# Softmax normalisation by block transposes, with a rewritten stage order, in an adaptive-layernorm transformer block

**Profile.** The page is one execution under the profiler, slowest core; times in us unless marked ns, Lnnn a source line. Parts: engine busy times, 40 slices in busy tenths (PEclk is TensorE's granted clock), DMA queues, the critical chain, the costliest instruction groups (busy, mean ns, idle before and its releaser), DMA issues.

```text
span 340.5 us, 4684 instructions
## 1 busy us (share of the span) xinstructions
PE 275.5 (81%) x1696; PEld 190.4 (56%) x1696; DVE 245.1 (72%) x443; ACT 127.3 (37%) x197; POOL 122.0 (36%) x94
## 2 busy tenths in 40 slices
PE   1689177687878799898799998988979898847894
PEld 0276025572125589776267788733658773436893
DVE  6226245999699999965999998269998717896222
ACT  1003010244762103298721143996201499420120
POOL 6006200636940234146604342474133045215303
PEclk9979859977599989999999999999978999977999
DMA  7992899735260000752201119310030000001001
GB/s 213 404 387 93 109 119 330 323 98 61 51 92 2 0 34 3 95 77 36 62 0 52 44 28 126 40 47 31 2 93 0 4 3 33 0 0 64 0 0 63
DMA packets 19358, 27.39 MB, mean 80 GB/s; under 512 B 3328, under 2 KB 12672, under 8 KB 18824
## 3 DMA queue, kind: packets, MB, share of 16 engines
q1 hardware_dynamic: 19336, 27.10, 33.4%
HBM read 16.92 MB, written 2.11 MB: 56 GB/s over the span
## 4 chain that ended last, share of the span: by engine, by line
DVE 35%; PE 25%; issue 19%; POOL 10%; DMA 5%; ACT 3%; SPq 2%; POOLq 0%; DVEq 0%
DVE z_sb L669 8%; PE gen_ps L859 8%; DVE mx L637 6%; PE gen_ps L757 4%; PE sc_ps L791 2%; DVE h_t L598 2%; DMA wmod_sb<-in_wmod 2%; DVE z_sb L671 2%; DVE o_sb L673 2%; DVE z_sb L664 2%; SPq L350 2%; DVE shuf L612 2%; DVE o_sb L666 2%; DVE o_lo L679 2%; PE sc_ps L787 2%
## 5 line engine op out<-in xcount | busy, mean ns | idle before, releaser
L859 PE MATMUL gen_ps<-h_t,wmod_sb 128*128 128x128 f32 x512 | 61.6, 281 | 2.4 <-issue 1.5
L859 PEld LDWEIGHTS gen_ps<-h_t,wmod_sb 128*128 128x128 f32 x512 | 60.4, 197 | 5.1 <-DVE a_t L707 2.8
L637 DVE TENSOR_REDUCE mx<-sc_ps 128x4 f32<-128x1024 f32 (+1 forms) x48 | 57.2, 1214 | 0.9 <-PE sc_ps L791 0.8
L491 ACT ACTIVATE probs<-sc_ps 128x1024 f32<-128x1024 f32 x48 | 46.2, 1022 | 11.7 <-PE sc_ps L816 9.8
L422 POOL TENSOR_SCALAR_AFFINE_SELECT probs<-probs 128x2048 f32<-128x2048 f32 x16 | 32.3, 2019 | 37.6 <-ACT probs L491 37.6
L787 PE MATMUL sc_ps<-mask_sb,ident_sb 128*128 128x256 bf16 (+1 forms) x96 | 31.4, 327 | 15.3 <-DVE mx L637 11.5
L408 POOL TENSOR_TENSOR raw<-raw,rope_sb 128x512 f32<-128x512 f32 (+1 forms) x12 | 15.1, 1258 | 53.6 <-DVE shuf L612 53.6
L757 PE MATMUL gen_ps<-h_t,wq_sb 128*128 128x256 f32 x128 | 30.7, 397 | 2.3 <-DVE h_t L598 2.3
L707 DVE SCALAR_TENSOR_TENSOR a_t<-gen_ps,b_sb,act_s 128x128 f32<-128x128 f32 x32 | 9.7, 345 | 29.6 <-ACT act_s L532 29.5
L532 ACT ACTIVATE act_s<-gen_ps,b_sb 128x128 f32<-128x128 f32 x32 | 10.0, 364 | 51.4 <-PE gen_ps L859 51.3
L838 PE MATMUL pv_ps<-probs,v 128*32 128x512 f32 x192 | 26.1, 639 | 3.1 <-DVE o_sb L666 1.5
(11 more groups left out here) (86 smaller groups left out, 499.3 us busy)
## 6 DMA issues: line engine op xcount, KB each, us to landing
wmod_sb<-in_wmod SPq DMA_DIRECT2D x12, 512.0 KB, 11.3
q_st<-pieces SPq DMA_DIRECT2D x24, 128.0 KB, 5.0
wmod_sb<-pieces SPq DMA_DIRECT2D x24, 128.0 KB, 4.4
x_sb<-in_x SPq DMA_DIRECT2D x4, 512.0 KB, 9.8
wmod_sb<-in_w SPq DMA_DIRECT2D x1, 2048.0 KB, 13.9
gate_sb<-gate_dram SPq DMA_DIRECT2D x8, 256.0 KB, 3.6
out<-x_sb SPq DMA_DIRECT2D x8, 256.0 KB, 2.0
k_st<-pieces SPq DMA_DIRECT2D x24, 64.0 KB, 2.9
```

Source lines behind the costliest of these rows:

```text
L491: nc.scalar.activation(probs[:, n % 3, j:j + 2], sc_ps[:, j:j + 2], ACT.Exp, scale=DH ** -0.5).then_inc(exp_done, 1)
L637: nc.vector.reduce_max(mx[:, qt, part * heads:(part + 1) * heads], sc_ps[:, 2 * (s % 2):2 * (s % 2) + 2].rearrange("p b n -> p (b n)").rea ...
L859: last = nc.tensor.matmul(bank[:, s * S + m * P:s * S + (m + 1) * P], w12_sb[:, k, col:col + P], h_t[1][:, k, t * P:(t + 1) * P], start=(k ...
```

**Starting point.**

| what | value |
|---|---|
| median of 3 runs | 342.18 us (341.47 to 344.88) |
| the profiled execution, span | 340.5 us |
| TensorE matmul busy | 275.5 us (81%) |
| VectorE busy | 245.1 us (72%) |
| ScalarE busy | 127.3 us (37%) |
| GpSimd busy | 122.0 us (36%) |
| chain that ended last | VectorE 35%, TensorE 25%, issue 19%, GpSimd 10%, DMA 5%, ScalarE 3% |

**Reference program.**

```python
NHQ, NHKV, HEAD_DIM = 32, 8, 16                      # x: (4, 256, 512)
mod = (_silu(L0_c) @ L0_wmod).reshape(4, 6, 1, -1)
sa, ca, ga, sb, cb, gb = (mod[:, i] for i in range(6))
ga = (2 * (ga >= 0) - 1) * jnp.maximum(jnp.abs(ga), 0.25)   # gb likewise
h = _layernorm(x) * (1 + ca) + sa
q, k, v = h @ Wq, h @ Wk, h @ Wv                     # heads, _rope on q and k
scores = jnp.where(causal, einsum('bkgqd,bkmd->bkgqm', qg, k) / sqrt(16), -inf)
x = x + ga * (softmax(scores) @ v) @ Wo
h = _layernorm(x) * (1 + cb) + sb
x1, x2 = jnp.split(einsum('bsk,mk->bsm', h, w12) + b12, 2, axis=-1)   # w12: (1024, 512)
x = x + gb * (einsum('bsm,nm->bsn', _silu(x1) * x2, w3) + b3)         # w3: (512, 512)
```

**Modification.** The values now stand in the first 16 columns and the ones in the last 16 for both halves. VectorE transposes each 32x32 block of `pv_ps[0]` (in `keep`, which moves from ScalarE to VectorE) and of `pv_ps[1]` (in `norm`) into `pv_t`. There each sum is one column, so one reciprocal reads 32 elements of a partition; a broadcast multiply packs both halves, and a third block transpose writes `o_sb`. `pv_ps[0]` and `pv_ps[1]` are free for the next tile once their transposes are done. The product of gate and `b3` is made once, in four rows, and comes with the gate by DMA in place of a GpSimd multiply in each batch. The three schedule texts (first, middle, last) are replaced by one explicit order of all stages; modulation stages and the `qk` stages of the next batch stand earlier in places (`mods.0.0` is first), and `up` and `down` at other places among `max`, `st` and `pv`.

```diff
--- before.py
+++ after.py
+NB = G * P // 32
...
+ORDER = """
+    mods.0.0 ln.1.0.0 ln.1.0.1 xn.1.0.0 xn.1.0.1 modt.0.0 tr.1.0.0 tr.1.0.1 qk.0.0 ln.1.1.0 qk.0.1 rot.0.0 low.0.0
+    split.0.0 rot.0.1 ln.1.1.1 qk.0.2 split.0.1 xn.1.1.0 mods.1.0 xn.1.1.1 low.0.1 rot.0.2 tr.1.1.0 split.0.2
+    low.0.2 tr.1.1.1 mods.2.0 qk.1.0 max.0.0 max.0.1 rot.1.0 wsplit.0 max.0.2 max.0.3 split.1.0 neg.0.0 max.0.4
+    ln.1.2.0 qk.1.1 max.0.5 rot.1.1 max.0.6 low.1.0 qk.1.2 mt.0.0 max.0.7 wsplit.1 max.0.8 max.0.9 max.0.10 xn.1.2.0
+    max.0.11 st.0.0 neg.0.1 modt.1.0 mt.0.1 ln.1.2.1 st.0.1 split.1.1 low.1.1 tr.1.2.0 st.0.2 rot.1.2 pv.0.0 low.1.2
+    st.0.3 keep.0.0 xn.1.2.1 pv.0.1 split.1.2 st.0.4 pv.0.2 norm.0.0 st.0.5 tr.1.2.1 pv.0.3 pv.0.4 keep.0.1
+    osplit.0.0 norm.0.1 pv.0.5 max.1.0 max.1.1 wo.0.0 osplit.0.1 max.1.2 ln.2.0.0 max.1.3 neg.1.0 qk.2.0 max.1.4
+    xn.2.0.0 max.1.5 qk.2.1 rot.2.0 wo.0.1 low.2.0 max.1.6 split.2.0 tr.2.0.0 max.1.7 ln.2.0.1 qk.2.2 rot.2.1 mt.1.0
+    max.1.8 low.2.1 max.1.9 xn.2.0.1 up.0.0.0 max.1.10 max.1.11 split.2.1 tr.2.0.1 ln.1.3.0 up.0.0.1 st.1.0 ln.1.3.1
+    neg.1.1 xn.1.3.0 up.0.1.0 mt.1.1 st.1.1 rot.2.2 pv.1.0 tr.1.3.0 asplit.0.0 xn.1.3.1 up.0.1.1 st.1.2 tr.1.3.1
+    keep.1.0 down.0.0 st.1.3 low.2.2 pv.1.1 split.2.2 norm.1.0 st.1.4 pv.1.2 osplit.1.0 st.1.5 pv.1.3 keep.1.1
...
+    up.2.0.1 st.3.0 mt.3.1 up.2.1.0 st.3.1 up.2.1.1 asplit.2.0 asplit.2.1 pv.3.0 st.3.2 keep.3.0 down.2.0 st.3.3
+    norm.3.0 pv.3.1 st.3.4 pv.3.2 keep.3.1 st.3.5 osplit.3.0 pv.3.3 norm.3.1 pv.3.4 pv.3.5 wo.3.0 osplit.3.1
+    ln.2.3.0 down.2.1 xn.2.3.0 wo.3.1 tr.2.3.0 ln.2.3.1 xn.2.3.1 up.3.0.0 tr.2.3.1 up.3.0.1 asplit.3.0 up.3.1.0
+    up.3.1.1 asplit.3.1 down.3.0 down.3.1
 """
...
-        z_sb = sb("z_sb", [P, G * P])
+            b3_rows = early.enter_context(nc.sbuf_tensor("b3_rows", [64, D], F32))
+
+        pv_t = sb("pv_t", [P, NH, NB, 32])
+        inv_z = sb("inv_z", [P, NH, NB])
         act_s = sb("act_s", [P, 2, 2, P])
         o_hi = sb("o_hi", [P, 2, G * P], F32R)
-        gate_sb = sb("gate_sb", [P, 2, D])
+        gate_sb = sb("gate_sb", [P, 3, D])
...
+                if branch == 0:
+                    sp.dma_start(gate_sb[:, 0], gate_dram[0, b].partition_broadcast(P)).then_inc(got_gate[0], 16)
+                else:
+                    sp.dma_start(gate_sb[:, 1:3], gate_dram[1:3, b].partition_broadcast(P)).then_inc(got_gate[1], 16)
...
-                    if t == 0:
-                        pool.wait_ge(got_gate[1], 16 * (b + 1))
-                        pool.wait_ge(got["b3"], 16)
-                        if b:
-                            pool.wait_ge(x2b_ready, NT * b)
-                        nc.gpsimd.tensor_tensor(gb3_sb[:], gate_sb[:, 1], b3_sb[:], ALU.mult).then_inc(gb3_ready, 1)
-                        pool.wait_ge(gb3_ready, b + 1)
+                    pool.wait_ge(got_gate[1], 16 * (b + 1))
                     pool.wait_ge(xn_ready, NTH[("xn", 2, b, t)] + 1)
-                    nc.gpsimd.tensor_tensor(x_sb[:, b, t], x_sb[:, b, t], gb3_sb[:], ALU.add).then_inc(x2b_ready, 1)
+                    nc.gpsimd.tensor_tensor(x_sb[:, b, t], x_sb[:, b, t], gate_sb[:, 2], ALU.add).then_inc(x2b_ready, 1)
                 elif e[0] == "qk":
...
-                            nc.scalar.copy(v1[:, b % 2, :, h, :, 16 * h:16 * h + 16], src[:, :, h]).then_inc(v_ready, 1)
+                            nc.scalar.copy(v1[:, b % 2, :, h, :, 0:DH], src[:, :, h]).then_inc(v_ready, 1)
...
-                elif e[0] == "keep":
-
-                    _, b, qt = e
-                    n = NTH[e]
-                    act.wait_ge(got["halves"], 16)
-                    act.wait_ge(pv_done, NU * b + LAST_PV[qt][0] + 1)
-                    if n == 0:
-                        act.wait_ge(gate_stored, 32)
-                    if n >= 2:
-                        act.wait_ge(gated_ready, ngated(("wo", *divmod(n - 2, NT))) + 1)
-                    nc.scalar.activation(o_sb[:, n % 2], pv_ps[0][:], ACT.Copy, scale=halves_sb[:, 0:1]).then_inc(kept, 1)
-                    if n:
-                        act.wait_ge(o_ready, 2 * n)
-                    nc.scalar.activation(z_sb[:], pv_ps[0][:], ACT.Copy, scale=halves_sb[:, 1:2]).then_inc(kept, 1)
...
+                    dve.wait_ge(gate_step, 4)
+                    dve.wait_ge(got["b3"], 16)
+                    nc.vector.tensor_tensor(b3_rows[32:32 + B, :], b3_rows[32:32 + B, :], g_rows[32:32 + B, :], ALU.mult).then_inc(gate_step, 1)
...
+                elif e[0] == "keep":
+
+                    _, b, qt = e
+                    n = NTH[e]
+                    dve.wait_ge(pv_done, NU * b + LAST_PV[qt][0] + 1)
+                    if n == 0:
+                        dve.wait_ge(gate_stored, 48)
+                    else:
+                        dve.wait_ge(o_ready, n)
+                    nc.vector.transpose(pv_t[:, 0].rearrange("p b r -> p (b r)"), pv_ps[0][:]).then_inc(turned, 1)
                 elif e[0] == "norm":
+
                     _, b, qt = e
                     n = NTH[e]
                     dve.wait_ge(pv_done, NU * b + LAST_PV[qt][1] + 1)
-                    dve.wait_ge(kept, 2 * n + 2)
-                    for c in range(2):
-
-                        w, k = slice(c * 2 * P, (c + 1) * 2 * P), 8 * n + 4 * c
-
-                        nc.vector.scalar_tensor_tensor(z_sb[:, w], pv_ps[1][:, w], halves_sb[:, 0:1], z_sb[:, w],
-                                                       ALU.mult, ALU.add).then_inc(norm_step, 1)
-                        nc.vector.scalar_tensor_tensor(o_sb[:, n % 2, w], pv_ps[1][:, w], halves_sb[:, 1:2], o_sb[:, n % 2, w],
-                                                       ALU.mult, ALU.add).then_inc(norm_step, 1)
-                        dve.wait_ge(norm_step, k + 1)
-                        nc.vector.reciprocal(z_sb[:, w], z_sb[:, w]).then_inc(norm_step, 1)
-                        dve.wait_ge(norm_step, k + 3)
-                        nc.vector.stream_shuffle(z_sb[:, w], z_sb[:, w], SWAP).then_inc(norm_step, 1)
-                        dve.wait_ge(norm_step, k + 4)
-                        nc.vector.tensor_tensor(o_sb[:, n % 2, w], o_sb[:, n % 2, w], z_sb[:, w], ALU.mult).then_inc(o_ready, 1)
+                    nc.vector.transpose(pv_t[:, 1].rearrange("p b r -> p (b r)"), pv_ps[1][:]).then_inc(turned, 1)
+                    dve.wait_ge(turned, 2 * n + 2)
+                    nc.vector.reciprocal(inv_z[:], pv_t[:, :, :, DH]).then_inc(norm_step, 1)
+                    dve.wait_ge(norm_step, 2 * n + 1)
+                    nc.vector.tensor_tensor(pv_t[:, 0].rearrange("p b (h d) -> p h b d", h=NH), pv_t[:, :, :, 0:DH],
+                                            inv_z[:].unsqueeze(3).to_broadcast([P, NH, NB, DH]), ALU.mult).then_inc(norm_step, 1)
+                    dve.wait_ge(norm_step, 2 * n + 2)
+                    if n >= 2:
+                        dve.wait_ge(gated_ready, ngated(("wo", *divmod(n - 2, NT))) + 1)
+                    nc.vector.transpose(o_sb[:, n % 2], pv_t[:, 0].rearrange("p b r -> p (b r)")).then_inc(o_ready, 1)
...
                     if first and before:
-
-                        if h == 0:
-                            pe.wait_ge(kept, 2 * before)
-                        else:
-                            pe.wait_ge(norm_step, 8 * before - 2)
+                        pe.wait_ge(turned, 2 * before - 1 + h)
```

More of the change, by code:

```diff
@@ new lines @@
+ORDER = """
[10 more added lines that the diff above has]
+    keep.1.0 down.0.0 st.1.3 low.2.2 pv.1.1 split.2.2 norm.1.0 st.1.4 pv.1.2 osplit.1.0 st.1.5 pv.1.3 keep.1.1
+    pv.1.4 pv.1.5 norm.1.1 max.2.0 wo.1.0 max.2.1 max.2.2 osplit.1.1 ln.2.1.0 asplit.0.1 max.2.3 max.2.4 qk.3.0
+    xn.2.1.0 wo.1.1 low.3.0 max.2.5 neg.2.0 rot.3.0 max.2.6 qk.3.1 max.2.7 max.2.8 mt.2.0 down.0.1 split.3.0
+    ln.2.1.1 max.2.9 tr.2.1.0 qk.3.2 rot.3.1 max.2.10 xn.2.1.1 up.1.0.0 split.3.1 max.2.11 neg.2.1 tr.2.1.1 low.3.1
+    up.1.0.1 st.2.0 asplit.1.0 mt.2.1 up.1.1.0 rot.3.2 up.1.1.1 st.2.1 down.1.0 st.2.2 pv.2.0 split.3.2 st.2.3
+    keep.2.0 norm.2.0 pv.2.1 low.3.2 st.2.4 osplit.2.0 keep.2.1 pv.2.2 st.2.5 pv.2.3 norm.2.1 pv.2.4 pv.2.5 max.3.0
+    osplit.2.1 max.3.1 wo.2.0 max.3.2 max.3.3 ln.2.2.0 max.3.4 max.3.5 wo.2.1 xn.2.2.0 max.3.6 tr.2.2.0 max.3.7
+    neg.3.0 asplit.1.1 ln.2.2.1 max.3.8 up.2.0.0 xn.2.2.1 down.1.1 mt.3.0 max.3.9 tr.2.2.1 max.3.10 max.3.11 neg.3.1
+    up.2.0.1 st.3.0 mt.3.1 up.2.1.0 st.3.1 up.2.1.1 asplit.2.0 asplit.2.1 pv.3.0 st.3.2 keep.3.0 down.2.0 st.3.3
+    norm.3.0 pv.3.1 st.3.4 pv.3.2 keep.3.1 st.3.5 osplit.3.0 pv.3.3 norm.3.1 pv.3.4 pv.3.5 wo.3.0 osplit.3.1
+    ln.2.3.0 down.2.1 xn.2.3.0 wo.3.1 tr.2.3.0 ln.2.3.1 xn.2.3.1 up.3.0.0 tr.2.3.1 up.3.0.1 asplit.3.0 up.3.1.0
+    up.3.1.1 asplit.3.1 down.3.0 down.3.1
@@ L77, with entry @@
 """
 def make_schedule():
[L82 to L93, removed]
+    def entry(word):
+        kind, *numbers = word.split(".")
+        return (kind, *(int(i) for i in numbers))
@@ L96 @@
```

(31 more changed lines are left out.)

**Outcome.** The kernel now needs 6.1% less time.

The changed kernel took 320.77 us (318.06 to 321.62, 4 runs) against 342.72 us for the kernel before beside it. The ratio is 0.9386, 95% interval 0.9339 to 0.9433: 22 us faster. The profiled execution has a span of 318.8 us against 340.5.

A forecast was written before the change was run, and what follows sets the result against it. The prediction took VectorE and TensorE to hold the kernel in turn. It summed 342.2 - 16 (60 to 300 us) - 5 (tail) - 3 (b3 and opening) = 318 us, with a range of 309 to 330 us.

The forecast's parts named there:

- The cost per tile: Normalisation of each query tile on VectorE: old half passes 7.1 us, new transposes, reciprocal and multiply 3.1 us, 4.0 us less.
- 32 us less VectorE work over the eight tiles: VectorE's normalisation over the whole run: 4.0 us less per tile, 32 us less work over eight tiles.
- TensorE's idle time as the cap and the source: 16 of 30 us, from 60 to 300 us: From 60 to 300 us: VectorE's gain is capped by TensorE's 30 us of idle time; 16 us of it expected.
- The tail, where both tiles of the last batch normalise almost bare, 5 us: End of the kernel: both tiles normalise almost bare there, so the shorter normalisation should give 5 us.
- b3 and the opening, 3 us, called a guess: One GpSimd multiply fewer in the last tiles and earlier modulation in the opening: perhaps 3 us more, a guess.
- The way to a slower kernel, 344 us: Transposes and strided multiply at twice the estimate, plus merged normalisation and order adding TensorE waits: 344 us; slower by over 1% 0.02.

**Why the prediction was right in its sum, with its largest term resting on idle time that was not the source.**

The main cause of the 22 us is the rebuilt normalisation on VectorE. With the old order of stages put back and only the new normalisation (and b3) left, the kernel took 324.2 us against 341.9 before: 17.6 of the 22 us. The new order without the new normalisation took 357.4 us, 15.5 us slower than the kernel before. In the last tile of the kernel before TensorE waited 4.4 us for VectorE's normalised output, 6.6 us over the run; with the whole new normalisation, in either order, none is left.

| normalisation | old order | new order |
|---|---|---|
| as before (ScalarE copies, merges, reciprocal of 2 x 256 columns) | 342 us | 357.4 us |
| block transposes, reciprocal of 512 columns | 334.4 us | 336.4 us |
| block transposes, reciprocal of 32 columns | 324.2 us | 320.8 us |

- **The cost per tile.** The prediction took 7.1 us for the old passes and 3.1 for the new ones. The new ones measured 3.28 us: three transposes of 0.707 to 0.717 us, a reciprocal of 0.354, a multiply of 0.790. The old ones, added up by the means of their groups, are 7.55 us: the multiply took 0.648 us on average, and the prediction used the 0.42 of the last tile. Close enough. The Trainium skill (VectorE: DVE Perf Modes, Rules for kernel authors) calls VectorE's transpose the fastest way to turn 32x32 blocks; no run here had another way to compare.
- **32 us less VectorE work over the eight tiles.** This term was too large. VectorE's busy time fell by 23.1 us, 245.1 to 222.0. With the old order kept and only the normalisation and b3 changed it fell by 27.9 us, which leaves 4.8 of the 9 us to the new order: other operations of VectorE last longer in it, the subtraction after the rotary embedding (`shuf`) 10.7 us over its 12 instructions instead of 7.4, the first rounded piece of the maxima 6.5 us instead of 4.8; with the old order they took 7.3 and 4.8. The other 4 us are in good part overlap: the old merges followed one another every 0.40 us though each is shown as 0.475 long, and all passes of the last tile took 6.85 us from start to end, not 7.1, so 3.6 us less per tile.
- **TensorE's idle time as the cap and the source: 16 of 30 us, from 60 to 300 us.** This is the step that missed, though its number came out. From the first to the last of the maxima (54.5 to 268.8 us) the kernel took 15.7 us less, but TensorE's idle time there fell by 3.6 us only, 26.2 to 22.6; 12.1 us are less busy time, by some 35 matmuls that the new order puts elsewhere and by a clock of 0.96 instead of 0.94. With the old order kept it was the same: 11.4 us less, 2.0 of them idle time. Over the whole run 13.9 us of idle time went, 5.9 of them ahead of the first maxima and 4.5 behind the last, and 7.8 us are shorter matmuls (275.5 to 267.7 us for the same 1696). The prediction had no term for the clock. What the clock gives back in time is less than 7.8 us: in the executions of the kernel before, 0.909 went with 344.1 us and 0.948 with 340.3, so the 0.028 between the two profiles is worth some 3 us, an estimate. The stretches differ too, since 60 to 300 us reaches 31 us past the last maxima, into what is counted as the tail below; that 16 and 15.7 agree is partly luck.
- **How a wait costs more than its length.** In the kernel before the 4.4 us wait in the last tile was followed by matmuls of 0.63 us instead of 0.40, at a granted clock of 0.50 until 308.5 us. After the change TensorE has no gap there and the clock stays at 1.00. That all of the clock's rise from 0.924 to 0.952 comes from waits that are gone is not shown: the kernel before itself varied from 0.909 to 0.948.
- **The tail, where both tiles of the last batch normalise almost bare, 5 us.** Measured 4.3 us from the last of the maxima to the end. With the old order and the new normalisation it was 6.7 us; the new order leaves 22 more matmuls to the tail (365 instead of 343).
- **b3 and the opening, 3 us, called a guess.** The opening, up to the first maxima, gave 1.7 us, and only with the new order: in the profiles of the five kernels with it the first maxima started at 51.2 to 53.5 us, in the three with the old order at 54.2 to 54.6. b3 gave nothing: with its product made by GpSimd in every batch again, the kernel took 319.0 us, not to be told from 320.8.
- **The way to a slower kernel, 344 us.** It needed transposes at twice the estimate, which did not happen, and an order that adds waits on TensorE. The second half was real, and hidden by the new normalisation. In the second and third batch of the new order ScalarE splits a tile's normalised output before it takes the last exponentials; in the last batch a copy of `pv_ps[0]` stands in that place and waits for the normalisation as well. With the old normalisation one such pair of exponentials started 8.0 us after the pair before it, after the change 2.8 us; TensorE's waits for late exponentials at the product with the values were 12.6 us, 8.6 of them behind the split, against 0.5. That this explains all of the 15.5 us is not shown, since no run moved the split or the copy alone. Waits for the maxima also rose, from 11.5 us in the kernel before to 15.8, and those for late exponentials at the scores fell from 6.7 to 0.6. Of the 14.3 us by which the span grew, 7.8 are idle time of TensorE and 6.5 are longer matmuls, at a clock of 0.912.

The parts don't add. With the old normalisation the new order costs 15.5 us, with the transposes and the wide reciprocal 2.0, and with the transposes and the narrow one it wins some 3.5 us (324.2 to 320.8); the last two differences are small, and their two sides were measured beside different runs of the kernel before. The reciprocal is worth 10.2 us in the old order and 15.7 in the new one, the rest of the rebuild (transposes in place of ScalarE's copies and the merges) 7.7 and 21.0. The order helps only with the short normalisation. Little more is to be had from it: with reciprocal and multiply left out altogether, 9.2 us of VectorE work, the kernel still took 318.1 us.

**What to carry to other kernels.**

Where every value of a row stands many times over, turn the blocks first and compute on one copy: three transposes cost 2.1 us per tile, the reciprocals fell from 3.48 to 0.354 us, and two copies of ScalarE, four merges and two shuffles went with them. An order of stages is good for some durations and bad for others, here 15.5 us worse with the old normalisation and some 3.5 better with the new one; when both change at once, run each alone before giving credit. Price a saving on an engine that feeds TensorE by TensorE's waits and by the slower matmuls that follow them, and stop when they run out: here 24.0 us of work counted at 0.65 us per us, and the last 9.2 us at some 0.3. Check a term of a forecast by its source as well as by its size: the stretch of the maxima was 15.7 us shorter where 16 were forecast, with 3.6 of them from the idle time that was to give them.

**What the runs showed of the hardware.**

A VectorE instruction can be held for as long as GpSimd works on SBUF. Timeline of GpSimd, then of VectorE, of the kernel after (start us, us):

```profile
58.41 4.70 POOL L419 TENSOR_TENSOR wo_lo<-probs,wo_hi 128x2048 fp32r<-128x2048 f32 x1 [6.83 <-ACT wo_hi L486]
```

```profile
58.66 4.49 DVE L630 TENSOR_SCALAR m<-mx 128x32 bf16<-128x32 f32 x1
```

A scaling of 32 columns that otherwise takes 0.18 us lasted 4.49 us and ended within 0.05 us of GpSimd's subtraction, which ends at 58.41 + 4.70 = 63.11 us. In the kernel before the same scaling lasted 3.54 us beside the same subtraction. The maxima, which read PSUM, kept to 1.208 to 1.226 us through the whole run. The old normalisation's multiply, which reads two tiles of SBUF, was held too, kernel before:

```profile
289.26 2.01 POOL L422 TENSOR_SCALAR_AFFINE_SELECT probs<-probs 128x2048 f32<-128x2048 f32 x1 [0.45 <-ACT probs L491]
```

```profile
289.41 2.14 DVE L673 TENSOR_TENSOR o_sb<-o_sb,z_sb 128x256 f32<-128x256 f32 x1
...
294.51 0.42 DVE L673 TENSOR_TENSOR o_sb<-o_sb,z_sb 128x256 f32<-128x256 f32 x1
```

The Trainium skill (GPSIMD Engine Reference, Specifications) says that GpSimd shares its SBUF interfaces with VectorE, with contention for VectorE instructions in a 2-port mode or with two SBUF inputs. The trace agrees for the multiply with its two SBUF inputs, 2.14 us against 0.42. The scaling has one SBUF input, 4.49 us against 0.18, and no row here shows in which mode it ran. Such waits are booked as busy time of VectorE, so they hide from a count of idle time.

The reciprocal costs (3.353 - 0.354) / 480 = 6.2 ns per column of float32, against some 1.4 ns (0.717 us over 512) for a transpose. A multiply of 512 columns took 0.790 us, about as much as one transpose, so by these figures the reciprocal is worth shrinking by transposes and the multiply is not.
